# Turning the identity in TensorE's norm waits, and context loads ahead of weight loads

**Profile.** How to read it: one execution, slowest core, us unless ns; L and a number is a source line. 1 busy time by engine, 2 the same in 40 slices (tenths; PEclk the granted TensorE clock), 3 DMA queues, 4 the chain that set the end, 5 groups by cost and what they waited for, 6 DMA issues and landing times. The chain is left out here.

```text
span 2017.7 us, 35207 instructions
## 1 busy us (share of the span) xinstructions
PE 1945.5 (96%) x13398; PEld 1793.0 (89%) x13398; DVE 1248.9 (62%) x2224; ACT 899.1 (45%) x1364; POOL 878.7 (44%) x448
## 2 busy tenths in 40 slices
PE   7999999789999997999999989999999999999998
PEld 6989889678989987899999889999999999999998
DVE  5353443435353456778787777666666666666664
ACT  4343443334343444555555544444444444444442
POOL 0111112001211212655556545666666666666664
PEclk9999999889999998999999989999999999999999
DMA  7311111121111123545488289999999999999990
GB/s 224 100 32 43 38 37 44 45 85 35 45 32 43 34 81 90 145 141 148 137 187 206 69 167 179 184 188 193 185 191 191 186 191 190 188 187 196 186 183 21
DMA packets 336308, 254.55 MB, mean 126 GB/s; under 512 B 52388, under 2 KB 327142, under 8 KB 336136
## 3 DMA queue, kind: packets, MB, share of 16 engines
q1 hardware_dynamic: 336136, 252.25, 59.8%
HBM read 251.14 MB, written 1.05 MB: 125 GB/s over the span
## 5 line engine op out<-in xcount | busy, mean ns | idle before, releaser
L1611 POOL TENSOR_TENSOR f_w_lo<-f_wt,f_w_hi 128x1024 fp32r<-128x1024 f32 x198 | 537.2, 2713 | 312.4 <-ACT f_w_hi L1607 308.3
L70 PE MATMUL bank<-t_xn_hi,f_w_hi 128*128 128x256 f32 (+1 forms) x2120 | 597.4, 282 | 5.3 <-issue 2.3
L71 PE MATMUL bank<-t_xn_lo,f_w_hi 128*128 128x256 f32 (+1 forms) x2120 | 594.0, 280 | 0.0
L72 PE MATMUL bank<-t_xn_hi,f_w_lo 128*128 128x256 f32 (+1 forms) x2120 | 593.6, 280 | 0.0
L70 PEld LDWEIGHTS bank<-t_xn_hi,f_w_hi 128*128 128x128 f32 (+1 forms) x2120 | 400.5, 189 | 12.0 <-issue 3.1
L71 PEld LDWEIGHTS bank<-t_xn_lo,f_w_hi 128*128 128x128 f32 (+1 forms) x2120 | 400.7, 189 | 5.0
L72 PEld LDWEIGHTS bank<-t_xn_hi,f_w_lo 128*128 128x128 f32 (+1 forms) x2120 | 400.3, 189 | 0.0
L1607 ACT ACTIVATE f_w_hi<-f_wt 128x1024 fp32r<-128x1024 f32 x297 | 314.0, 1057 | 81.2 <-DVE f_wt L1597 81.0
L1597 DVE STREAM_TRANSPOSE f_wt<-f_nat 128x512 f32<-128x512 f32 x396 | 245.7, 677 | 0.0
L1796 DVE TENSOR_TENSOR f_sgc<-bank,r_comb 128x256 f32<-128x256 f32 x99 | 42.0, 424 | 258.0 <-ACT bank L1712 253.5
L1712 ACT ACTIVATE bank<-bank 128x256 f32<-128x256 f32 x99 | 36.4, 368 | 337.0 <-PE bank L72 336.9
(11 more groups left out here) (304 smaller groups left out, 4180.3 us busy)
## 6 DMA issues: line engine op xcount, KB each, us to landing
f_nat<-in_L_ffn_w SPq DMA_DIRECT2D x352, 256.0 KB, 6.7
f_rows<-in_L_attn_in_proj_w SPq DMA_DIRECT2D x264, 128.0 KB, 2.9
m_nat_c<-in_L_attn_out_proj_w SPq DMA_DIRECT2D x32, 512.0 KB, 4.1
f_cols<-in_L_ffn_w SPq DMA_DIRECT2D x32, 512.0 KB, 11.2
f_rows<-in_L_ffn_w SPq DMA_DIRECT2D x32, 512.0 KB, 11.4
a_w_nat<-in_L_xattn_Wo SPq DMA_DIRECT2D x31, 512.0 KB, 3.7
f_cols<-in_L_ffn_w SPq DMA_DIRECT2D x32, 384.0 KB, 8.5
f_nat<-in_L_ffn_shared_w SPq DMA_DIRECT2D x44, 256.0 KB, 6.5
```

What stands on the lines that cost most here:

```text
L70: pe.matmul(out, sh, mh, start=first and i == 0, stop=False)
L71: pe.matmul(out, sh, ml, start=False, stop=False)
L72: mm = pe.matmul(out, sl, mh, start=False, stop=last and i == n - 1)
L1611: return eng.tensor_tensor(f.w_lo[:, at.par, w, :], f.wt[:, at.par, w, :], f.w_hi[:, at.par, w, :].bitcast(F32), ALU.subtract)
```

**Timings so far.**

| | before |
|---|---|
| time, median of 3 runs | 2017.38 us (2015.98 to 2018.14) |
| the profiled execution's own time | 2019.76 us |
| its span | 2017.7 us |
| TensorE busy (PE) | 1945.5 us (96%) |
| VectorE, ScalarE, GpSimd busy | 1248.9, 899.1, 878.7 us |
| mean granted TensorE clock | 0.981 |

**Reference program.**

```python
x = x + xattn(layernorm(x), ctx)   # ctx 2 x 2048 x 512; 16 query heads, 8 key/value heads of 128
x = x + mixer(layernorm(x))        # state-space layer: 64 heads of 64, state 128, inner width 4096
x = x + ffn(layernorm(x))          # 16 experts (704 wide, top 6) and a shared expert (1408)

def layernorm(x):
    return (x - mean(x)) / sqrt(var(x) + 1e-5)
def xattn(h, ctx):
    q, k, v = h @ Wq, ctx @ Wk, ctx @ Wv
    return softmax(q @ k.T / sqrt(128)) @ v @ Wo   # per head; two query heads share k, v
```

**Change tried.** Two things change. In the attention block the first four context loads of the second batch stand ahead of the key and value weights of head 9, two more behind these, and the last two behind one output weight; a fourth turn is placed among the value products of head 6; ScalarE copies three turned context blocks before the second softmax of head 7 and the output weight after it; and the output product stands after turn 10 and no longer after turn 8. In the two later blocks TensorE turns the identity into a bank that nobody reads: 15 times ahead of its wait for the mixer's normed rows and 10 times ahead of the wait for their low part; in the expert layer 32, 7 and 10 times.

```diff
--- before.py
+++ after.py
@@ -93,7 +93,7 @@
     GR = SB // 2
     FILLS = SB // 2
     UNITS = 2 * KVH
-    EARLY_TURNS = 5
+    EARLY_TURNS = 6
     LAST = 2 * HEADS - 1
     x_in = sem("x_in")
     ln_chain, ln_var, ln_std, ln_xn, ln_turned, ln_hi, ln_lo = (
@@ -235,14 +235,17 @@
                 first, second, after = 2 * p, 2 * p + 1, 2 * p + 2
                 turning = after == KVH
                 if turning:
-                    load_ctx(1, 0)
-                    load_ctx(1, 1)
+                    for i in range(4):
+                        load_ctx(1, i)
                 load_wk(after + 1)
                 load_wv(after + 1)
+                if turning:
+                    load_ctx(1, 4)
+                    load_ctx(1, 5)
                 load_wo(2 * second)
                 if turning:
-                    for i in range(2, 2 * CH):
-                        load_ctx(1, i)
+                    load_ctx(1, 6)
+                    load_ctx(1, 7)
                 load_wv(after + 2)
                 load_wo(2 * second + 1)
                 load_wo(2 * after)
@@ -460,15 +463,20 @@
                     act.wait_ge(v_filled, FILLS * PAIRS_OF_HEADS)
                     act.activation(wo_split(LAST, True), a.kv_nat[:, :, :, :].rearrange("p w k d -> p (w k d)"), ACT.Copy).then_inc(last_hi, 1)
                 softmax(second, 0)
-                hi_wo(2 * first + 1 if after < HEADS else LAST - 1)
-                softmax(second, 1)
-                if after == KVH:
-                    for i in range(EARLY_TURNS - 2, SB - 2):
+                if after != KVH:
+                    hi_wo(2 * first + 1 if after < HEADS else LAST - 1)
+                    softmax(second, 1)
+                else:
+                    for i in range(EARLY_TURNS - 2, 7):
+                        hi_ctx(1, i)
+                    softmax(second, 1)
+                    hi_wo(2 * first + 1)
+                    for i in range(7, SB - 2):
                         hi_ctx(1, i)
                     hi_p(second, range(2))
                     for i in range(SB - 2, SB):
                         hi_ctx(1, i)
-                elif after < HEADS:
+                if after != KVH and after < HEADS:
                     hi_k(after, range(3))
                     hi_p(second, range(2))
                     hi_k(after, (3,))
@@ -909,7 +917,7 @@
                 if after == KVH:
                     for i in range(EARLY_TURNS - 2, SB - 2):
                         turn_ctx(1, i)
-                        if i == 8:
+                        if i == 10:
                             project_out(first, 1)
                     weigh_values(second, between=lambda: [turn_ctx(1, i) for i in range(SB - 2, SB)])
                     project_k(after)
@@ -1449,11 +1457,15 @@
                 rows = m.vec_rows[:, P:2 * P] if k == 0 else m.vec_rows[:, 2 * P:].rearrange("i (p k) -> i k p", k=4)[:, k - 1, :]
                 mm = pe.transpose(SBK[:, at:at + XB + 2], rows, t.ident[0:XB + 2, 0:XB + 2])
             mm.then_inc(vectors_turned, 1)
+            for n in range(15):
+                pe.transpose(YBK[:, 0:P], t.ident[:, :], t.ident[:, :])
             pe.wait_ge(m.ln_xn, 2)
             for g in range(2):
                 for k in range(4):
                     mm = pe.transpose(t.bank[g][:, k * P:(k + 1) * P], m.xn[:, (4 * g + k) * P:(4 * g + k + 1) * P], t.ident[:, :])
                 mm.then_inc(m.ln_turned, 1)
+            for n in range(10):
+                pe.transpose(YBK[:, 0:P], t.ident[:, :], t.ident[:, :])
             pe.wait_ge(m.ln_lo, 4)
             project_head(GBK[0:SSM_H, 0:TOK], 0)
             project_head(BC_BANK[0][:, 0:TOK], 1)
@@ -1979,12 +1991,16 @@
                 mm = pe.transpose(GBK[0][:, k * EXPERTS:(k + 1) * EXPERTS], f.gw[:, k * P:(k + 1) * P], t.ident[0:EXPERTS, 0:EXPERTS])
             mm.then_inc(gw_turned, 1)
             for b in range(BATCH):
+                for n in range(32 if b == 0 else 7):
+                    pe.transpose(UBK[1][:, 0:P], t.ident[:, :], t.ident[:, :])
                 pe.wait_ge(xn_ready, b + 1)
                 for g in range(2):
                     for k in range(4):
                         at = (4 * g + k) * P
                         mm = pe.transpose(t.bank[2 * b + g][:, k * P:(k + 1) * P], r.xn[:, b, at:at + P], t.ident[:, :])
                     mm.then_inc(turned, 1)
+            for n in range(10):
+                pe.transpose(UBK[1][:, 0:P], t.ident[:, :], t.ident[:, :])
             pe.wait_ge(gw_copied, 2)
             pe.wait_ge(xn_lo, 4)
             gate(At(0))
```

**Effect.** Run time stayed within half a per cent, down by 0.38%.

The time is 2010.04 us (median of 6, 2006.55 to 2011.51) against 2017.41 us before (median of 6): ratio 0.9962, 95% interval 0.9952 to 0.9972. That is 7.7 us less by the ratio, 7.4 by the medians. The profiled execution took 2010.4 us, its span is 2008.3 us, and the mean granted clock is 0.990 where it was 0.981. The spans differ by 9.4 us, 2 us more than the medians do, because the profiled execution of before lay 2.4 us above its median. By medians some of these gains differ by up to 1 us.

The account below looks back on a forecast made before the run. TensorE, busy 96% of the span, was taken to bound the kernel. Savings of 6.5 us (context wait), 2.5 us (last norm) and 1.5 us (mixer) sum to 10.5 us, giving 2007 us, 8 times in 10 between 2001 and 2013.

Parts of the forecast that it names:

- I keep 6.5 us: Attention block, context loads: TensorE's 6.98 us idle behind the output weight's split goes, and 6.5 us of it is gained.
- these returns: Attention block: softmax and weight copy between context copies, loads still waiting for turns and a weight, one more half-clock early turn.
- Expert layer, 2.5 us: Last norm wait: identity turns fill 5.7 us idle, the clock holds, some 30 instructions save 77 ns each; 2.5 us taken.
- count of instructions: Last norm: some 30 instructions, 16 turns and 14 products, save 77 ns each if the clock holds, 2.3 us.
- Mixer, 1.5 us: Mixer's norm wait of 2.1 us: 15 identity turns fit, 23 instructions save 1.8 us if the clock holds; 1.5 us taken.
- The slow case: Clock falls anyway, identity turns overrun both norm waits, 6.98 us return at the seventh context load: 2021 us; slower 0.03.

**Why the total was nearly right and its parts were not.**

- **Main cause.** The gain has two sources of similar size. The order of the context loads, made alone, took 3.6 us off (ratio 0.9982, 0.9973 to 0.9990), and the identity turns in the expert layer, made alone, 5.0 us (0.9975, 0.9967 to 0.9984). The attention part and the expert turns together, without the mixer's turns, took 8.9 us off (0.9956, 0.9943 to 0.9970), so they add up. The forecast was 2007 us, 10.5 us less; measured were 2010.04 us, 7.4 us less by the medians and 7.7 by the ratio (0.9952 to 0.9972). That the total came this near is luck in part: one term was 2.7 us too large, another 2.5 us too small, and a third, of 1.5 us, does not show.

- **"I keep 6.5 us" of the context wait: mis-sized, 3.8 us measured.** The step that failed took nearly the whole wait of 6.98 us for the third context load of the second batch as won. The whole attention part, made alone, gave 3.8 us (0.9972 to 0.9990, 2.0 to 5.6 us). The wait did vanish, but TensorE's waits in that stretch fell only from 18.5 to 15.9 us in the two profiles. The next things in line took its place: a softmax of 1.99 us and a weight copy of 1.04 us on ScalarE ahead of the copy of a turned block (TensorE idle 2.04 us), a load still on its way (1.28 us), the seventh load, which comes behind the output weight that ScalarE now copies later (1.98 us), and 2.0 us more waiting for probability low parts, where one more early turn was put among head 6's products. The prediction named these returns but gave them only half a microsecond. With only the order of the loads changed the gain was 3.6 us, so the fourth early turn, ScalarE's new order and the later output product added nothing that can be measured. In the four profiles with the new order of loads the granted clock from 370 to 425 us is 0.78 to 0.88 in the mean, in the four with the old one 0.69 to 0.78; so part of the gain may be clock and not idle time, which no run separates.

- **A single pair of traces overstates this stage.** Head 7's value products begin 7.4 us earlier after the change than before. But the mixer's first turn came at 775.6 us in that profile of before, and at 772.5, 773.5 and 773.0 us in the three other profiles with the same attention block; with the whole attention part it came at 768.2, 770.0 and 767.2 us (and at 767.9 with the order of the loads alone). The means differ by 773.7 - 768.5 = 5.2 us. The granted clock in the idle-ridden part of the block differs with them: from 370 to 425 us its mean (of eleven stretches of 5 us) is 0.69 in the profile of before and 0.78 in that of the kernel with identity turns alone, whose attention block is the same code. The Trainium skill ("TensorE: Matmul & The Clock Gate", section "What's actually happening") says that how many products run cold varies from run to run of one kernel, with the phase of the clock gate. The profiles agree that it varies, 0.69 against 0.78; no run here shows the phase.

- **Expert layer, 2.5 us: right mechanism, too small; 5.0 us measured (3.2 to 6.7).** The clock was at 0.50 through the turns of the normed rows before and at 1.00 with the identity turns; eight row turns took 1.09 us and not 1.97, and the fifteenth product began 12.59 us after the layer's first TensorE instruction and not 14.86, so 2.3 us were won at the front, as the prediction's count of instructions had it. What it missed is a second half-clock stretch: it is in all three profiles without the expert turns (0.62 and 0.69 from 1180 to 1190 us in that of before) and in only two of the five with them. Each time the clock falls during the experts' 32 gate products, of 32 columns each (in the whole change they begin at 1169.13 us and it falls just before 1172); in the other three profiles it stays at 1.00 through the same products. From the layer's first instruction to the end it is 858.1, 858.0 and 856.6 us without the turns; with them 855.7 twice, where that stretch is there, and 852.2, 852.6 and 852.7, where it is not. The timed executions with the expert turns alone fall into two groups, 2009.45 to 2011.81 and 2014.91 to 2015.56 us, 3.1 us apart at their nearest and 4.6 in their means, and the lengths with and without the stretch differ by 3.0 to 3.5 us, so the stretch may be what parts them; that is not shown. What decides whether the stretch comes stays open: the whole change has it and the same kernel without the mixer's turns has not, yet their expert layers are the same code.

- **The long fill is not needed.** With the 32 identity turns ahead of the expert layer's long wait left out and only the 7 and the 10 ahead of its short waits kept, the time was 2012.96 us (0.9976), within its interval the gain of all three fills. TensorE idled 4.67 us and the first eight row turns took 1.97 us, at half clock; then row turns and identity turns followed one another almost without a gap and the clock was full again before the products. Keeping the clock up through the long wait is not measurably better than getting it back in the short ones. The Trainium skill ("TensorE: Matmul & The Clock Gate", section "Part 4: PE-mode transpose") says that the full clock does not engage for transposes. By that rule the turns would have done nothing. Here it does not hold, at least for these fp32 turns, which the profile lists as matmuls: with only 128 x 128 turns on TensorE the clock was 1.00 from 1155 to 1163 us in the whole change, and the measurement decides.

- **Mixer, 1.5 us: no gain seen, and the cause is open.** The prediction took 122 ns for each of the 15 identity turns. In the profile of the kernel with identity turns alone they took just that, 1.86 us at a clock of 1.00; the turns of the normed rows came 2.96 us after the block's first instruction (2.95 before), and the step values were turned 11.4 us after it and not 13.6. In the profile of the whole change the clock was 0.55 and then 0.50 from 769 to 772 us, as they ran: they took 3.38 us, the turns of the normed rows came after 3.98 us, 1.03 us late, and the step values after 12.5 us. From the mixer's first instruction to the expert layer's it was 383.0 and 384.4 us with the turns, and 383.9 to 386.0 us in the six profiles without them, too close to tell a gain. In the whole change the 1.1 us was lost where the block waits for the other engines and the clock is at half (0.50 from 800 to 810 us; 0.58 and 0.74 from 805 to 815 us before). The timed runs show no gain: 0.9956 without these turns and 0.9962 with them, and 0.9975 and 0.9976 with the attention block as before. Their intervals, 1.7 to 2.7 us to either side, do not rule out 1.5 us.

- **The slow case did not come.** The prediction's way to no gain was that the clock falls all the same and the load wait comes back whole. Of the identity turns' stretches the clock fell in the mixer alone, in one of the two profiles that have them, and of the load wait's 6.98 us some 3 came back by the timed runs.

**What to carry to other kernels.**

Price the removal of a wait by what stands next in line for each buffer of the same pipeline (the copy behind a long activation, the load behind a later weight), and not by the wait's length; here a 7 us wait was worth 3.6 us. Harmless matrix work in TensorE's waits pays where a long run of products follows at once; look for short waits right ahead of them first, and size the fill for either clock, since the same 15 turns took 1.86 us in one profile and 3.38 us, at half clock, in another, where they delayed the real work by 1.03 us. Where idle time moves the granted clock, take several profiles of one kernel before reading a stage's gain from a pair.

**What was not expected of the hardware.**

The granted clock also falls where TensorE shows no idle time in the profile: it was 0.69 and 0.63 from 1170 to 1180 us with TensorE busy 5.00 of 5.00 us. It fell during the 32 gate products, which start every 0.11 us, as the products ahead of them do every 0.12, but have 32 columns and not 256. No run tests whether that is the cause, and in three other profiles the clock stayed at 1.00 through the same products. And turning the identity is enough to hold the full clock (1.00 from 1153 to 1157 us, with 32 of them on TensorE), while turns of 128 x 128 without other work brought it back from half: in the mixer of the whole change it fell as the 15 identity turns began, was 0.50 from 770 to 772 us and rose between 772 and 773 us (0.74), when the turns of the normed rows had followed them.
